# Attention pipeline of a fused attention and feed-forward kernel: transposes one step behind the scores, value products two, and fills regrouped

## The chip, the cores and the metric

The kernel runs on the 8 cores of one Trainium2 chip, each on 2 of 16 sequences (4096 tokens). Nothing is exchanged between cores. The metric is the device time of the slowest core in microseconds.

## The reference

One layer: attention with residual and layer norm, then a feed-forward part with ternary weights and 8-bit activations, again with residual and layer norm. Cut to what matters:

```python
qkv = x @ qkv_w + qkv_b                       # x (16, 2048, 1024) f32
q, k, v = jnp.split(qkv, 3, axis=-1)          # 16 heads of 64
local = _local_attention(heads(q), heads(k), heads(v))   # each query sees the 128 before it
pooled = x.reshape(B, nlat, chunk, D).mean(axis=2)       # 64 latent tokens of 32
rq = x @ rq_w + rq_b;  rkv = pooled @ rkv_w + rkv_b      # 4 latent heads of 64
lat_out = softmax(rq rk^T / 8, earlier chunks only) @ rv
remote = lat_out @ rout_w + rout_b
gate = sigmoid(local @ gl_w + remote_h @ gr_w)
mixed = gate * local + (1.0 - gate) * remote_h
x = layernorm(x + mixed @ out_w + out_b)
gate = silu(bitlinear(x, w_gate)); up = bitlinear(x, w_up)
x = layernorm(x + bitlinear(gate * up, w_down))
```

## The kernel before

Each engine has a program written out by hand; they meet at semaphores. The first part is attention, the second the feed-forward part, which the diff does not touch.

Attention is cut into 16 units of 256 tokens (NU = 16). A unit has 8 score steps: two query blocks g of 128 tokens, four quarters of the heads each. All engines loop over v (the unit whose steps run) and over j = 0 to 7, with s = 8v + j. In a step TensorE first does the scores of s (t_scores, L493, PSUM banks 0 and 1), the transposes of the probabilities of s-2 (t_trans, bank 2) and the value products of s-3 (t_pv, bank 3). Behind them come the fills, products that need no step of their own: the projections q, k, v of unit v+1 (four products each, 16 or 8 matmuls), its latent queries rq; the latent keys and values rkv and latent scores ls of unit v; and for unit v-1 the transposed latent probabilities at, their product lpv, the four products r to the model's width, the transposed local output lt, the four gate products g and the output products o (o2 and o3 one v later). x are the transposes of the input of unit v+2.

FILL (L49) lists the fills in this order, as (kind, part, unit against v). A fill takes the next of the banks 4 to 7 in turn; t_bank (L425) waits until the fill four places earlier has been evacuated (fill_before). So the list decides which evacuation each fill waits for, and the loops of TensorE, VectorE and ScalarE must follow it.

The other engines in a step: VectorE takes the row maximum of the scores in v_max (it copies the older keys' scores over the masked half of the window first, L864, then L867) and normalises the value products into localQ (v_nrm, L878 and L886); between them and the next step it evacuates k (L895), v (L905), rq, rkv, r (L978), does the latent softmax' parts and the mix (v_mix: L988 and L991, four pieces), and adds the output products to the residual (L1017). ScalarE copies the transposes out (a_pt, L1370), takes the exponentials (a_exp, L1362, four pieces), and evacuates q (L1351), the latent probabilities (a_at, L1391), lpv (L1398), lt (L1378), x (L1343), and takes the tanh of the gate (a_th, L1404). GpSimd masks the transposed probabilities into the two halves of the window (g_sel, L1569 and L1571), and subtracts for the mix (g_diff, L1544, four pieces).

The scores of s wait for the exponentials of s-1, as they share their banks. P has three slots, PTm and the maxima have two.

Beside this the feed-forward weights are prepared: in steps 0 to 47 their absolute values are summed, two pieces a step (VectorE every fourth piece, L1022, ScalarE the rest, L1412); at step 50 TensorE adds the sums (t_mean); from step 52 on GpSimd (L1554) and ScalarE (L1419) quantise them, four pieces in three steps, and ScalarE's queue stores them.

Of the kernel before, what the change touches and what calls it, by code (L numbers as in the profile page):

```python
# [25 lines left out]
NS = 8 * NU  # L26
# [7 lines left out]
NCH = 96  # L34
# [3 lines left out]
for _i in range(1, NTILE):  # L38
# [154 lines left out]
def build_program():  # L193
# [446 lines left out]
    def tensor_attention(e):  # L640
        e.wait_ge(sm["c_in"], 10 * 16)
        e.wait_ge(sm["v_setup"], 1)
        for v in range(-2, NU + 2):
            now, new, old = 0 <= v < NU, 0 <= v + 1 < NU, 0 <= v - 1 < NU
            last = 0 <= v - 2 < NU
            for j in range(8):
# [17 lines left out]
                if j == 1:  # L664
                    if new:
                        t_qk(e, "q", v + 1, 1)
                        t_qk(e, "q", v + 1, 2)
                    if old:
                        t_lpv(e, v - 1)
                if j == 2:  # L670
                    if new:
                        t_qk(e, "q", v + 1, 3)
# [3 lines left out]
                    if now:  # L676
                        t_rkv(e, v)
                if j == 3:
# [4 lines left out]
                    if new:  # L683
                        t_rq(e, v + 1)
                        t_qk(e, "k", v + 1, 0)
                if j == 4:
# [3 lines left out]
                    if new:  # L690
                        t_qk(e, "k", v + 1, 1)
                        t_qk(e, "k", v + 1, 2)
                if j == 5:
                    if new:
                        t_qk(e, "k", v + 1, 3)
# [3 lines left out]
                    if new:  # L699
                        t_v(e, v + 1, 0)  # L700
                if j == 6 and new:
                    t_v(e, v + 1, 1)
                    t_v(e, v + 1, 2)
                if j == 7:
                    if new:
                        t_v(e, v + 1, 3)
# [336 lines left out]
    def vector_attention(e):  # L1043
# [3 lines left out]
        for v in range(-2, NU + 2):  # L1047
            now, new, old = 0 <= v < NU, 0 <= v + 1 < NU, 0 <= v - 1 < NU
            last = 0 <= v - 2 < NU
            for j in range(8):  # L1050
# [5 lines left out]
                if 0 <= s - 3 < NS:  # L1056
                    v_nrm(e, s - 3)
# [8 lines left out]
                if j == 2:  # L1066
# [3 lines left out]
                    if now:  # L1070
                        v_rkv(e, v)
                if j == 3:
                    if now:
                        v_lsub(e, v)
                    if new:
                        v_rq(e, v + 1)
                        v_k(e, v + 1, 0)
# [583 lines left out]
```

## Time and profile before

| | us |
|---|---|
| runs of the kernel before: median (lowest to highest of 3) | 2458.67 (2389.76 to 2530.65) |
| profiled execution | 2387.58 |
| its span, slowest core | 2386.0 |
| spans of the 8 cores | 2368.1 to 2386.0 |

| engine | busy us | share of the span |
|---|---|---|
| TensorE | 2139.2 | 90% |
| VectorE | 1684.6 | 71% |
| ScalarE | 758.6 | 32% |
| GpSimd | 448.2 | 19% |

The span is that from the first to the last instruction of the slowest core in one profiled execution; the first feed-forward product starts at 993.8 us in it. Busy shares are averages over attention and the feed-forward part, which have different limits.

### The profile page before, as it was taken

Reading aid. Unit: us, or ns where it says so; the run is one execution under the profiler, and the core shown is the slowest. Engines: PE = TensorE matmul, PEld = TensorE weight load, DVE = VectorE, ACT = ScalarE, POOL = GpSimd, SP = SyncE. Lnnn points to the kernel's source line nnn. Section 1 sums busy time; section 2 is a strip of 40 time slices with the busy share of each in tenths; the row PEclk is TensorE's granted clock in tenths of the full one; section 3 lists DMA queues with packets and bytes.
Section 4 is the critical chain, followed back from the end, with each engine's and each line's share of the span. In section 5 each row is a group of like instructions: output and inputs, shape, how many; then the busy total and the mean of one; then the engine's idle time right before and its main releaser. Section 6 shows DMA issues by size and latency. Waiting matters only on the chain.

```text
span 2386.0 us, 42432 instructions; the slowest of 8 cores (2368.1 to 2386.0 us)
## 1 busy us (share of the span) xinstructions
PE 2139.2 (90%) x13474; PEld 1151.5 (48%) x13474; DVE 1684.6 (71%) x2862; ACT 758.6 (32%) x1474; POOL 448.2 (19%) x576
## 2 busy tenths in 40 slices
PE   3788888989999965498999999999999999999997
PEld 2456655656666642144444444444444444444443
DVE  3778787877877784466885875875866866828864
ACT  1466665666667661121210210211201201201100
POOL 1033332555555561000000000000000000000001
PEclk9899999999999987699999999999999999999998
DMA  9866665455666542322243332332332332322312
GB/s 286 219 195 203 196 213 185 139 182 169 192 191 194 190 154 102 144 92 106 89 163 121 132 133 97 126 140 106 133 135 98 141 140 89 124 73 105 124 71 106
DMA packets 91685, 345.76 MB, mean 145 GB/s; under 512 B 10704, under 2 KB 23376, under 8 KB 77136
## 3 DMA queue, kind: packets, MB, share of 16 engines
q1 hardware_dynamic: 63504, 285.83, 35.0%
q10 hardware_dynamic: 23040, 46.15, 5.1%
q0 software_dynamic: 4928, 11.08, 2.9%
q8 instruction: 117, 1.92, 0.3%
q14 instruction: 96, 0.79, 0.1%
HBM read 291.18 MB, written 62.91 MB: 148 GB/s over the span
## 4 chain that ended last, share of the span: by engine, by line
PE 71%; DVE 7%; ACT 5%; issue 5%; DVEq 5%; DMA 5%; ACTq 1%; POOL 0%; SPq 0%; POOLq 0%
PE ps L748 32%; PE ps L797 19%; PE ps L452 6%; PE ps L627 4%; DMA slab<-tff 2%; PE ps L463 2%; ACT P L1362 2%; DVEq L990 1%; DVE pm L1225 1%; DVEq L866 1%; PE ps L529 1%; DVEq L1226 1%; ACT qT L1351 1%; PE ps L547 1%; PE ps L474 1%
## 5 line engine op out<-in xcount | busy, mean ns | idle before, releaser
L748 PE MATMUL ps<-xqT,ring 128*128 128x512 bf16 x4096 | 895.6, 380 | 9.2 <-DVE inner L1199 7.8
L748 PEld LDWEIGHTS ps<-xqT,ring 128*128 128x128 fp8e4 x4096 | 399.7, 98 | 491.2 <-issue 20.1
L1498 ACT ACTIVATE sg<-ps,mcols 128x512 f32<-128x512 f32 x256 | 175.9, 687 | 1061.4 <-PE ps L748 995.4
L797 PE MATMUL ps<-ring,q 128*128 128x512 fp8e4 x2048 | 445.4, 379 | 1.6 <-ACT xqT L1480 1.6
L797 PEld LDWEIGHTS ps<-ring,q 128*128 128x128 bf16 x2048 | 200.0, 98 | 241.4 <-issue 4.3
L1199 DVE TENSOR_TENSOR inner<-sg,ps 128x512 f32<-128x512 f32 x256 | 175.3, 685 | 183.2 <-PE ps L748 181.2
L1225 DVE TENSOR_REDUCE pm<-inner 128x512 f32<-128x2048 f32 x56 | 206.3, 3685 | 2.7 <-DVE inner L1199 2.4
L1362 ACT ACTIVATE P<-ps,nmax 128x128 bf16<-128x128 f32 x512 | 146.2, 374 | 146.4 <-DVE nmax L867 146.0
L1174 DVE TENSOR_TENSOR qt<-inner,sxbc 128x512 f32<-128x512 f32 x256 | 175.5, 686 | 3.8
L452 PE MATMUL ps<-xhT,wk 128*128 128x256 bf16 x1024 | 137.5, 297 | 39.2 <-ACT th L1404 33.7
L1184 DVE TENSOR_SCALAR q<-qt 128x512 bf16<-128x512 f32 x256 | 107.8, 421 | 89.1 <-PE ps L797 89.0
L1608 POOL TENSOR_TENSOR ors<-omv,cols 128x1 f32<-128x1 f32 x32 | 13.1, 410 | 790.4 <-DVE omv L1283 790.4
L1569 POOL TENSOR_SCALAR_AFFINE_SELECT PTm<-PT 128x512 bf16<-128x512 bf16 x120 | 78.7, 656 | 366.6 <-ACT PT L1370 366.4
L452 PEld LDWEIGHTS ps<-xhT,wk 128*128 128x128 bf16 x1024 | 106.8, 106 | 66.2 <-issue 46.5
L627 PE MATMUL ps<-wo,mixT 128*128 128x512 bf16 x512 | 125.3, 389 | 7.3 <-DVE mixT L991 7.1
L452 PE MATMUL ps<-xhT,wq 128*128 128x256 bf16 x1024 | 125.8, 282 | 3.1 <-DVE vT L905 1.8
L463 PE MATMUL ps<-wv,xhT 128*128 128x512 bf16 x512 | 119.5, 383 | 9.9 <-DVE wv L845 9.4
L1608 POOL TENSOR_TENSOR yrs<-ymv,cols 128x1 f32<-128x1 f32 x32 | 7.0, 219 | 594.8 <-DVE ymv L1125 594.8
L1554 POOL TENSOR_SCALAR slab<-slab,mcols 128x1024 f32<-128x1024 f32 x96 | 110.9, 1160 | 16.4 <-DMA slab<-tff 16.1
L452 PEld LDWEIGHTS ps<-xhT,wq 128*128 128x128 bf16 x1024 | 101.1, 101 | 20.3 <-issue 3.7
L1419 ACT ACTIVATE slab<-slab,cols 128x1024 fp8e4<-128x1024 f32 x96 | 109.9, 1179 | 0.0
L1370 ACT ACTIVATE PT<-ps 128x512 bf16<-128x512 bf16 x128 | 76.7, 599 | 86.4 <-PE ps L529 85.6
(151 smaller groups left out, 2490.2 us busy)
## 6 DMA issues: line engine op xcount, KB each, us to landing
slab<-tff SPq DMA_DIRECT2D x192, 512.0 KB, 5.4
ring<-tape SPq DMA_DIRECT2D x96, 1024.0 KB, 4.7
res<-xin SPq DMA_DIRECT2D x32, 512.0 KB, 5.2
y1d<-res SPq DMA_DIRECT2D x32, 512.0 KB, 6.3
ys<-y1d SPq DMA_DIRECT2D x32, 512.0 KB, 7.0
y1nd<-ys ACTq DMA_DIRECT2D x32, 512.0 KB, 2.9
yb<-y1nd SPq DMA_DIRECT2D x32, 512.0 KB, 6.8
yout<-yb ACTq DMA_DIRECT2D x32, 512.0 KB, 2.7
```

Source lines behind the costliest of these rows:

```text
L452: mm = e.matmul(pf(bk, j * 256, (j + 1) * 256), w[:, (och * 8 + k) * 128:(och * 8 + k + 1) * 128], xh(u, k), start=(k == 0), stop=(k == 7))
L463: mm = e.matmul(pf(bk), xh(u, k, g * 128, (g + 1) * 128), A("wv")[:, k * 1024 + h * 512:k * 1024 + (h + 1) * 512], start=(k == 0), stop=(k ...
L627: mm = e.matmul(pf(bk), A("mixT")[:, c * 256 + g * 128:c * 256 + (g + 1) * 128], A("wo")[:, c * 1024 + h * 512:c * 1024 + (h + 1) * 512], ...
L748: mm = e.matmul(pf(bs + og % 4), seg[:, ((og % 8) * 8 + k) * 128:((og % 8) * 8 + k + 1) * 128], A("xqT")[:, (i % 2) * 4096 + k * 512:(i % ...
L797: mm = e.matmul(pf(bk + t), A("q2")[:, kk * 512 + t * 128:kk * 512 + (t + 1) * 128], seg[:, (kk % 16) * 512:(kk % 16 + 1) * 512], start=(k ...
L1174: e.tensor_tensor(A("qt")[:, (c % 2) * 512:(c % 2 + 1) * 512], A("inner")[:, c * 512:(c + 1) * 512], A("sxbc"), ALU.mult).then_inc(sm["v_q ...
L1199: e.tensor_tensor(A("inner")[:, c * 512:(c + 1) * 512], A("sg")[:, (c % 2) * 512:(c % 2 + 1) * 512], pf(bank_s(i) + (2 * c + 1) % 4), ALU. ...
L1225: e.tensor_reduce(A("pm"), src, AX.X, ALU.max, apply_absolute_value=True)
L1362: op = e.activation(A("P")[:, o:o + 128], pf(n // 2, n % 2 * 128, n % 2 * 128 + 128), AF.Exp, bias=A("nmax")[:, (s % 2) * 4 + n:(s % 2) * ...
L1419: e.activation(A("slab8")[:, (k % 4) * 1024:(k % 4 + 1) * 1024], A("slab")[:, (k % 4) * 1024:(k % 4 + 1) * 1024], AF.Sign, bias=A("cols")[ ...
L1498: e.activation(A("sg")[:, (c % 2) * 512:(c % 2 + 1) * 512], pf(bank_s(i) + (2 * c) % 4), AF.Silu, scale=A("mcols")[:, 0:1]).then_inc(sm["a ...
L1554: e.tensor_scalar(w, w, A("mcols")[:, mcol:mcol + 1], MAGIC, ALU.mult, ALU.add).then_inc(sm["g_p2"], 1)
```

## The change

TensorE's transposes are those of s-1 instead of s-2 and its value products those of s-2 instead of s-3; a_pt, g_sel and v_nrm follow, and t_mean's wait count with them. FILL is regrouped: q3 moves from step 2 to step 1, where lpv is now the first fill; k0 goes to step 2, k1 to step 3, k2 and k3 to step 4, v0 and v1 to step 5, v2 and v3 to step 6, and step 7 has no projection left. On ScalarE the evacuation of lpv (step 1) and the four tanhs (step 4) move ahead of the step's exponentials. On VectorE the evacuations follow the fills; in step 5 the third mix piece goes ahead of the v evacuations.

```diff
 FILL = [[("o", 2, -2), ("o", 3, -2), ("q", 0, 1), ("at", 0, -1)],
-        [("q", 1, 1), ("q", 2, 1), ("lpv", 0, -1)],
-        [("q", 3, 1), ("r", 0, -1), ("r", 1, -1), ("r", 2, -1), ("r", 3, -1), ("rkv", 0, 0)],
-        [("lt", 1, -1), ("ls", 0, 0), ("rq", 0, 1), ("k", 0, 1)],
-        [("g", 0, -1), ("g", 1, -1), ("g", 2, -1), ("g", 3, -1), ("k", 1, 1), ("k", 2, 1)],
-        [("k", 3, 1), ("x", 0, 2), ("x", 1, 2), ("v", 0, 1)],
-        [("v", 1, 1), ("v", 2, 1)],
-        [("v", 3, 1), ("o", 0, -1), ("o", 1, -1), ("lt", 0, 0)]]
+        [("lpv", 0, -1), ("q", 1, 1), ("q", 2, 1), ("q", 3, 1)],
+        [("r", 0, -1), ("r", 1, -1), ("r", 2, -1), ("r", 3, -1), ("rkv", 0, 0), ("k", 0, 1)],
+        [("lt", 1, -1), ("ls", 0, 0), ("rq", 0, 1), ("k", 1, 1)],
+        [("g", 0, -1), ("g", 1, -1), ("g", 2, -1), ("g", 3, -1), ("k", 2, 1), ("k", 3, 1)],
+        [("x", 0, 2), ("x", 1, 2), ("v", 0, 1), ("v", 1, 1)],
+        [("v", 2, 1), ("v", 3, 1)],
+        [("o", 0, -1), ("o", 1, -1), ("lt", 0, 0)]]
...
-        e.wait_ge(sm["v_nrm"], NCH // 2 + 2 - 3)
+        e.wait_ge(sm["v_nrm"], NCH // 2 + 2 - 2)
...
-                if 0 <= s - 2 < NS:
-                    t_trans(e, s - 2)
+                if 0 <= s - 1 < NS:
+                    t_trans(e, s - 1)
                 if s == NCH // 2 + 2:
                     t_mean(e)
-                if 0 <= s - 3 < NS:
-                    t_pv(e, s - 3)
+                if 0 <= s - 2 < NS:
+                    t_pv(e, s - 2)
...
-                if 0 <= s - 3 < NS:
-                    v_nrm(e, s - 3)
+                if 0 <= s - 2 < NS:
+                    v_nrm(e, s - 2)
...
                 if j == 5:
-                    if new:
-                        v_k(e, v + 1, 3)
                     if v == -1:
                         for n in range(9, len(STAGED)):
                             v_cast(e, n)
+                    if old:
+                        v_mix(e, v - 1, 2)
                     if new:
                         v_v(e, v + 1, 0)
-                    if old:
-                        v_mix(e, v - 1, 2)
+                        v_v(e, v + 1, 1)
...
-                if 0 <= s - 2 < NS:
-                    a_pt(e, s - 2)
+                if 0 <= s - 1 < NS:
+                    a_pt(e, s - 1)
+                if j == 1 and old:
+                    a_lpv(e, v - 1)
+                if j == 4 and old:
+                    for i in range(4):
+                        a_th(e, v - 1, i)
                 if 0 <= s < NS:
                     a_exp(e, s)
...
-                if j == 1:
-                    if new:
-                        a_q(e, v + 1, 1)
-                        a_q(e, v + 1, 2)
-                    if old:
-                        a_lpv(e, v - 1)
-                if j == 2 and new:
-                    a_q(e, v + 1, 3)
+                if j == 1 and new:
+                    for i in range(1, 4):
+                        a_q(e, v + 1, i)
                 if j == 3 and old:
                     a_lt(e, v - 1, 1)
-                if j == 4:
-                    if now:
-                        a_lexp(e, v)
-                    if old:
-                        for i in range(4):
-                            a_th(e, v - 1, i)
+                if j == 4 and now:
+                    a_lexp(e, v)
...
-                if 0 <= s - 2 < NS:
-                    g_sel(e, s - 2)
+                if 0 <= s - 1 < NS:
+                    g_sel(e, s - 1)
```

The loops of TensorE and VectorE issue the moved fills and their evacuations in the new order, unchanged in themselves.

## Rows read from the trace of the kernel before

**Rows 1.** The page's head: span and instructions of the profiled execution.

```profile
span 2386.0 us, 42432 instructions; the slowest of 8 cores (2368.1 to 2386.0 us)
```

**Rows 2.** Windows view: length, then busy us of each engine, clock, DMA share, GB/s.

```profile
430.00:860.00 430.00, 391.48 (x3621) 264.40 (x3620) 343.26 (x709) 283.11 (x575) 245.10 (x270) 0.98 0.58 183
...
994.00:2386.00 1392.00, 1357.71 (x6464) 625.56 (x6462) 960.05 (x1404) 201.50 (x284) 58.15 (x120) 0.99 0.31 114
```

**Rows 3.** TensorE's waits from 130 to 430 us: who for whom, sum, times, longest.

```profile
PE ps L452 <- ACT th L1404: 15.3, 6, 2.8
PE ps L602 <- ACT qT L1351: 11.3, 5, 2.6
```

**Rows 4.** The same from 430 to 860 us.

```profile
PE ps L452 <- ACT th L1404: 18.4, 8, 3.0
PE ps L602 <- ACT qT L1351: 10.0, 8, 1.8
```

**Rows 5.** Chain of waits in order of time: start, length, what.

```profile
152.42 5.32 PE ps L452 x32
...
428.25 5.32 PE ps L452 x32
...
787.57 5.32 PE ps L452 x32
```

**Rows 6.** TensorE's timeline over one late unit: start, length, line, count, idle before.

```profile
707.38 0.23 PE L517 MATMUL ps<-kT,qT 64*128 64x128 bf16 x2
...
714.14 0.23 PE L517 MATMUL ps<-kT,qT 64*128 64x128 bf16 x2
...
714.96 3.65 PE L452 MATMUL ps<-xhT,wq 128*128 128x256 bf16 x32
...
718.76 0.23 PE L517 MATMUL ps<-kT,qT 64*128 64x128 bf16 x2
...
724.60 0.60 PE L602 MATMUL ps<-latoT,wrout 128*128 128x256 bf16 x4 [1.81 <-ACT qT L1351]
...
731.67 0.39 PE L512 MATMUL ps<-kT,qT 64*128 64x256 bf16 x4
...
736.51 5.32 PE L452 MATMUL ps<-xhT,wk 128*128 128x256 bf16 x32 [2.15 <-ACT th L1404]
...
747.03 0.39 PE L512 MATMUL ps<-kT,qT 64*128 64x256 bf16 x4
...
759.34 0.39 PE L512 MATMUL ps<-kT,qT 64*128 64x256 bf16 x4
```

**Rows 7.** VectorE's timeline over the same unit.

```profile
719.38 0.09 DVE L861 MEMSET ps<- 1x2 f32 x2 [2.34 <-PE ps L519]
...
722.03 1.89 DVE L978 SCALAR_TENSOR_TENSOR hr<-ps,bcols 128x512 bf16<-128x512 f32 x3 [0.37 <-PE ps L602]
...
736.37 0.97 DVE L988 SCALAR_TENSOR_TENSOR d<-th,d 128x512 f32<-128x512 bf16 x1 [1.81 <-ACT th L1404]
...
739.99 0.69 DVE L895 TENSOR_TENSOR kT<-ps,bcols 128x512 bf16<-128x512 f32 x1 [1.09 <-PE ps L452]
```

**Rows 8.** ScalarE's timeline over the same unit.

```profile
714.81 0.60 ACT L1391 ACTIVATE lattnT<-ps 128x512 bf16<-128x512 bf16 x1
...
735.65 2.07 ACT L1404 ACTIVATE th<-ps 128x512 bf16<-128x512 f32 x4
...
744.49 1.14 ACT L1362 ACTIVATE P<-ps,nmax 128x128 bf16<-128x128 f32 x4 [1.25 <-DVE nmax L867]
```

**Rows 9.** GpSimd's timeline over the same unit.

```profile
734.52 5.38 POOL L1544 TENSOR_TENSOR d<-localT,hr 128x512 f32<-128x512 bf16 x4
```

**Rows 10.** TensorE's timeline at steps 4 and 6 of an early unit.

```profile
262.78 5.08 PE L452 MATMUL ps<-xhT,wk 128*128 128x256 bf16 x32 [2.80 <-ACT th L1404]
...
273.16 0.39 PE L512 MATMUL ps<-kT,qT 64*128 64x256 bf16 x4
```

**Rows 11.** VectorE's timeline at the same place.

```profile
263.19 1.49 DVE L988 SCALAR_TENSOR_TENSOR d<-th,d 128x512 f32<-128x512 bf16 x1 [2.42 <-POOL d L1544]
```

More of the change, by code:

```diff
@@ L664, in tensor_attention @@
                 if j == 1:
+                    if old:
+                        t_lpv(e, v - 1)
                     if new:
@@ L667, in tensor_attention @@
                         t_qk(e, "q", v + 1, 2)
-                    if old:
-                        t_lpv(e, v - 1)
+                        t_qk(e, "q", v + 1, 3)
                 if j == 2:
-                    if new:
-                        t_qk(e, "q", v + 1, 3)
                     if old:
@@ L677, in tensor_attention @@
                         t_rkv(e, v)
+                    if new:
+                        t_qk(e, "k", v + 1, 0)
                 if j == 3:
@@ L684, in tensor_attention @@
                         t_rq(e, v + 1)
-                        t_qk(e, "k", v + 1, 0)
+                        t_qk(e, "k", v + 1, 1)
                 if j == 4:
@@ L690, in tensor_attention @@
                     if new:
-                        t_qk(e, "k", v + 1, 1)
                         t_qk(e, "k", v + 1, 2)
+                        t_qk(e, "k", v + 1, 3)
                 if j == 5:
-                    if new:
-                        t_qk(e, "k", v + 1, 3)
                     if v + 2 < NU:
@@ L700, in tensor_attention @@
                         t_v(e, v + 1, 0)
+                        t_v(e, v + 1, 1)
                 if j == 6 and new:
-                    t_v(e, v + 1, 1)
                     t_v(e, v + 1, 2)
+                    t_v(e, v + 1, 3)
                 if j == 7:
-                    if new:
-                        t_v(e, v + 1, 3)
                     if old:
@@ L1071, in vector_attention @@
                         v_rkv(e, v)
+                    if new:
+                        v_k(e, v + 1, 0)
                 if j == 3:
@@ L1076, in vector_attention @@
                         v_rq(e, v + 1)
-                        v_k(e, v + 1, 0)
+                        v_k(e, v + 1, 1)
                 if j == 4:
@@ L1081, in vector_attention @@
                     if new:
-                        v_k(e, v + 1, 1)
+                        v_k(e, v + 1, 2)
                     if old:
@@ L1085, in vector_attention @@
                     if new:
-                        v_k(e, v + 1, 2)
+                        v_k(e, v + 1, 3)
                 if j == 5:
-                    if new:
-                        v_k(e, v + 1, 3)
                     if v == -1:
@@ L1092, in vector_attention @@
                             v_cast(e, n)
+                    if old:
+                        v_mix(e, v - 1, 2)
                     if new:
                         v_v(e, v + 1, 0)
-                    if old:
-                        v_mix(e, v - 1, 2)
+                        v_v(e, v + 1, 1)
                 if j == 6:
@@ L1100, in vector_attention @@
                     if new:
-                        v_v(e, v + 1, 1)
                         v_v(e, v + 1, 2)
+                        v_v(e, v + 1, 3)
                 if j == 7:
@@ L1105, in vector_attention @@
                         v_lp(e, v)
-                    if new:
-                        v_v(e, v + 1, 3)
                     if old:
```

2 lines of the change are left out of this document (removed).

## The prediction

> **What bounds the kernel now.** I read the page first. The profiled execution spans 2386.0 us [rows 1] (2387.6 us as a run) and falls in three parts: attention up to about 940 us, a hand-over to 994 us, the feed-forward part after it. The diff touches attention alone, so the last 1392 us [rows 2] stay. The runs shown have a median of 2458.67 us and a lowest of 2389.76 us; the sum below is made against 2387.6 us.
>
> The windows view comes next: from 430 to 860 us TensorE is busy 391 of 430 us and VectorE 343 [rows 2]. The reader is to see that the two are near each other: what TensorE no longer waits for, VectorE must keep up with. The waits of TensorE say what it waits for [rows 3, 4]: the k projections for the tanh (L452 behind ACT th), 15.3 us over 130 to 430 and 18.4 us after, and the fourth latent output product for the evacuation of q3 (L602 behind ACT qT), 11.3 and 10.0 us. The chain of waits in order of time has the k1/k2 pair of a unit (a unit is the 8 steps j0 to j7 of one v) at 152.42, 428.25 and 787.57 us [rows 5]: 5 units of 55.2 us, then 7 of 51.3 us. In the earlier ones ScalarE and VectorE also sum the weights. Last I read the timelines of one late unit on each engine [rows 6 to 9], and the same place in an early one [rows 10, 11].
>
> **The two waits removed.** At j4 the k pair starts at 736.51 after 2.15 us of idle time, and its 32 matmuls take 5.32 us, where the q pair, also 32, takes 3.65 us at 714.96 [rows 6]: the clock fell to its lower level behind that wait, which costs another 1.7 us. The pair's bank is freed by a tanh, and the tanhs stand behind this step's exponentials (735.65, [rows 8]). The diff puts them ahead of a_exp. The new first tanh then starts when its gate product is done, two or more products before k2 is due, so wait and slow matmuls (3.8 us) go. The four tanhs take 2.07 us [rows 8] and delay the exponentials to about 4.7 us after the step's start; the step's TensorE work is 6.05 us, so that hides. At j2 the fourth r product waits 1.81 us (724.60, [rows 6]), 10.0 / 8 = 1.25 us on average [rows 4]. With q3 moved to j1 this goes too.
>
> **The distance.** Scores of s already wait for the exponentials of s-1 (one score bank pair), so transposes of s-1 behind them are ready at once, as those of s-2 were. From a transpose to its value product it is one step before and after; ScalarE's copy and GpSimd's selects between them stay in the same slot. P has three slots, PTm two, and v_nrm moves with the products. I cost this at nothing in the loop. No DMA moves past another on SP or GpSimd; g_sel keeps its place ahead of g_diff, g_xb and g_lp. At the drain one step goes: I put 2 us on it (between 0 and one short step, 4.6 us from 714.14 to 718.76, [rows 6]), nearer the low end, since the hand-over after it depends on mixes and stores.
>
> **The walk through a late unit, from its j0 at 0.** In the trace that is 707.38; the next unit starts at 759.34 [rows 6], 51.96 later. A step costs 0.82 us ahead of its fills (714.14 to 714.96, [rows 6]); a fill of 16 matmuls costs 1.75 us.
> - j0: unchanged, 6.76 us.
> - j1: was 4.62 us (714.14 to 718.76). It gains q3, 1.75, and its first fill, lpv, now wants lattnT, which ended at 714.81 + 0.60 = 715.41 [rows 8], where the fill could start at 714.96: a new wait of 0.5. j2 starts at 13.65.
> - j2: r comes first, then rkv, which needs the bank of r0. VectorE starts on the scores 0.62 us after they start (719.38) and is free for r0 after its maximum and normalisation, some 2.9 us after the step's start; its first hr takes 0.69 us, a bit over a third of 1.89 [rows 7]. TensorE has done 0.82 + 1.75 by 2.57 and waits until 3.65: a new wait of 1.1. With rkv 1.35 and k0 1.75 j3 starts at 20.4. VectorE's new k0 evacuation ends as the next scores do, so it hides here.
> - j3: unchanged, 5.3. j4 starts at 25.7; it was 24.3 (731.67). TensorE is 1.4 us later, since one more fill stands ahead.
> - j4: 0.82 + 1.75 + 3.5 = 6.05. j5 starts at 31.75; it was about 34.4.
> - j5: now the chain that decides is another. g_diff's first piece is ready (5.38 / 4 = 1.35 after 734.52, [rows 9]) 4.2 us after j4 starts, so v_mix 0 starts at 30.0; it was 29.0 (736.37). From there VectorE does mix 0, k, mix 1, k and only then the maximum of j5. The exponentials started 8.1 us after the mix (744.49), of which 1.1 was a wait for k1 (before 739.99, [rows 7]) that goes; with their 1.14 us scores of j6 can start at 38.2. Another unit has longer mixes there; I take 38.2 to 39.8. It was 39.65 (747.03).
> - j6: 5.1 as before (ScalarE's x copies, slab pieces and exponentials are its chain). j7 starts at 43.3 to 44.9.
> - j7: was 7.2; v3 is gone, so 5.4. The next unit starts at 48.7 to 50.3, middle 49.5, against 51.96 (759.34).
>
> So this unit wins 2.4 us; it had 0.56 us more wait at r than the average, so I take 1.8 us. Eight units: 14.4 us. Where the removed 5 us (3.8 + 1.25) go: 1.6 to the two new waits, the rest mostly to j5 and j6, where TensorE waits for v_k 3 and then for the maximum behind two mixes. That is the stall's new place.
>
> **Early units.** There v_mix 0 (263.19, [rows 11]) already waits for GpSimd's difference, not for the tanh, and scores of j6 follow it by 9.97 us (273.16, [rows 10]). Two weight sums on ScalarE keep the tanh late, so part of the 2.80 us wait stays. The gain is step 7's 1.75 less j4's lateness of 1.4, 0.4 at least, and at most the 2.4 of the late unit; I take 1.0, below the middle because VectorE has another sum in every second step. Five units: 5 us.
>
> Sum: 14.4 + 5 + 2 = 21.4 us. 2387.6 - 21.4 = **2366 us**, 0.9% faster. With 0.4 and 2.4 us a unit as bounds over 13 units the gain is 5 to 33 us with the drain's 0 to 2: 2354 to 2382, the likeliest case's own range.
>
> **A page on the mix.** Mix 0's first operation takes 0.97 us at 736.37 while GpSimd subtracts [rows 7, 9]. The Trainium skill, SBUF — State Buffer, "Who interferes with whom", says that a VectorE instruction with two SBUF inputs is blocked for the whole of a GpSimd instruction that reads SBUF. By that, if every operation of mixes 0 and 1 met a piece of 1.35 us, j6 would be some 2 us later per unit and the gain near nothing; by the row it is a part of this.
>
> **Rivals.**
> - *All of it is won*: VectorE's slack takes the mixes in, and no new wait arises. Waits 15.3 + 11.3 + 18.4 + 10.0 = 55 us [rows 3, 4] and 11 slow pairs of 1.7 us, 19 us, go: 2387.6 - 74 = 2314 us. For it: VectorE idles 20% of the late stretch [rows 2]. Against: the order in its queue puts mixes ahead of the maximum.
> - *All is given back*: the chain v_mix to maximum to exponentials sets the unit, and j4's lateness moves it. The unit stays: 2385 us, within 10 of it.
> - *Slower, the clock*: TensorE gets four waits of 0.5 to 1.5 us where it had two. If behind each the clock falls as it does behind the tanh wait, 1.7 us each, a unit costs 6.8 us more, less 1.8 won: 5 us, over 13 units 65 us: 2453 us. It passes 2% (48 us) from 3.7 us a unit, more than three of four waits followed by slow matmuls. Against: behind the 1.81 us at 724.60 the 4 matmuls take 0.60 us [rows 6], the full rate.
>  The Trainium skill, TensorE: Matmul & The Clock Gate, "A second HAM failure mode: psum-queue depth-cycling", tells of just such short idle times between groups that make the clock swing; no row here shows it behind waits this short.
>
> **Chances.** Forecast 0.45 (2354 to 2382), given back 0.27, all won 0.13, slower by the clock 0.06, and 0.09 for something between the forecast and all won. This kernel's measurement tells about 2% from no change, 48 us. Faster by over 2%: 0.15; within: 0.78; slower: 0.07. The range reaches down to 2330, past which only the case of all won lies, and up to 2450, to the clock's rival; executions of one kernel here already differ from 2389.76 to 2530.65, and part of that can fall on this number.
>
> **What would show it.** Right: no wait of L452 for th in the late units and a k pair of about 3.6 us; the wait of L602 for qT gone; new waits of about 0.5 (lpv for lattnT) and 1.1 us (rkv for hr) a unit; TensorE waiting at j5 and j6 for kT and P; units of about 49.5 us late and 54 early. Wrong: a late unit under 48 us (VectorE's chain was no bound) or over 51 (given back); matmuls at the lower clock behind waits near 1 us; value products waiting for PTm, which would mean that the distance costs something.

## The result and the profile after

The changed kernel takes 0.9969 of the time before, 95% interval 0.9959 to 0.9979: 0.3% faster, some 7 us of 2390 (its median is 2384.5 us). The forecast was 2366 us, 0.9% faster. By 2% the two are the same. The medians of both kernels also hold executions in a slower state of the chip; all ratios here leave these out.

The head of the changed kernel's page:

```profile
span 2383.5 us, 42432 instructions; the slowest of 8 cores (2369.2 to 2383.5 us)
```

The windows view, columns as in [rows 2]:

```profile
430.00:860.00 430.00, 385.87 (x3592) 256.91 (x3592) 347.21 (x709) 283.94 (x575) 247.06 (x269) 0.99 0.64 183
...
994.00:2386.00 1392.00, 1355.15 (x6462) 624.91 (x6460) 959.90 (x1404) 201.83 (x284) 58.15 (x120) 0.99 0.34 114
```

The feed-forward part is as it was. In the late stretch TensorE is busy 386 us instead of 391 us: it does the same work with less of it at the lower clock (granted clock 0.99, it was 0.98). VectorE's 347 us were 343 us. TensorE's waits from 130 to 430 us, which answer to [rows 3]:

```profile
PE ps L512 <- ACT P L1359: 13.0, 8, 2.0
PE ps L486 <- DVE hr L976: 5.5, 5, 1.4
PE ps L452 <- ACT th L1401: 5.5, 5, 1.3
PE ps L463 <- DVE kT L893: 4.6, 10, 0.7
```

And from 430 to 860 us, for [rows 4]:

```profile
PE ps L512 <- ACT P L1359: 13.0, 15, 1.2
PE ps L463 <- DVE kT L893: 12.2, 11, 1.2
PE ps L486 <- DVE hr L976: 10.0, 8, 2.4
PE ps L590 <- ACT lattnT L1388: 3.7, 8, 0.6
PE ps L547 <- DVE vT L903: 2.2, 3, 0.7
PE ps L627 <- DVE mixT L989: 1.9, 2, 1.0
PE ps L452 <- ACT th L1401: 0.5, 1, 0.5
```

The wait for the tanh fell from 18.4 to 0.5 us in the late stretch and that for q3 is gone. In their place stand six others, none of which had 3 us of its own before except the one for P (7.1 us): the seven shown sum to 43.5 us, where TensorE's waits of this stretch summed to 37.0 us before. So the gain here is the clock: the k pair no longer runs slowly, while the time spent waiting did not shrink.

The late unit that answers to the one of [rows 6], from TensorE's timeline (the slowest core is now core 7):

```profile
708.07 0.23 PE L517 MATMUL ps<-kT,qT 64*128 64x128 bf16 x2
...
714.84 0.23 PE L517 MATMUL ps<-kT,qT 64*128 64x128 bf16 x2
...
716.25 0.38 PE L590 MATMUL ps<-lattnT,rvbd 128*128 128x256 bf16 x2 [0.44 <-ACT lattnT L1388]
...
721.81 0.23 PE L517 MATMUL ps<-kT,qT 64*128 64x128 bf16 x2
...
725.62 1.03 PE L486 MATMUL ps<-wrv,poolT 128*128 128x256 bf16 x8 [1.09 <-DVE hr L976]
...
728.74 0.23 PE L517 MATMUL ps<-kT,qT 64*128 64x128 bf16 x2
...
734.03 0.39 PE L512 MATMUL ps<-kT,qT 64*128 64x256 bf16 x4
...
736.55 3.66 PE L452 MATMUL ps<-xhT,wk 128*128 128x256 bf16 x32
740.14 0.39 PE L512 MATMUL ps<-kT,qT 64*128 64x256 bf16 x4
...
745.09 1.89 PE L463 MATMUL ps<-wv,xhT 128*128 128x512 bf16 x8 [1.20 <-DVE kT L893]
747.81 0.39 PE L512 MATMUL ps<-kT,qT 64*128 64x256 bf16 x4 [0.84 <-ACT P L1359]
...
752.40 0.39 PE L512 MATMUL ps<-kT,qT 64*128 64x256 bf16 x4
...
757.91 0.39 PE L512 MATMUL ps<-kT,qT 64*128 64x256 bf16 x4
```

The step lengths, from the start of the scores of one step to the next, for the unit before that the prediction walked, for this unit and the forecast of it, and for two more:

| us | j0 | j1 | j2 | j3 | j4 | j5 | j6 | j7 | unit |
|---|---|---|---|---|---|---|---|---|---|
| before, unit at 707 | 6.8 | 4.6 | 7.6 | 5.3 | 10.1 | 5.3 | 5.1 | 7.2 | 52.0 |
| forecast | 6.8 | 6.9 | 6.75 | 5.3 | 6.05 | 6.4 to 8.0 | 5.1 | 5.4 | 48.7 to 50.3 |
| after, unit at 708 | 6.8 | 7.0 | 6.9 | 5.3 | 6.1 | 7.7 | 4.6 | 5.5 | 49.8 |
| after, unit at 758 | 6.8 | 7.0 | 6.9 | 5.3 | 6.1 | 7.7 | 5.4 | 6.1 | 51.2 |
| after, unit at 656 | 6.8 | 7.0 | 6.9 | 5.3 | 6.3 | 8.0 | 5.2 | 6.2 | 51.7 |

So the walk foretold its own unit within 0.3 us of its middle. The other units went another way. The late ones are units 7 to 14; cut like the steps above, at the first scores, they take (medians over the 8 cores; the last row counts the cores on which the k pair ran at the lower clock before):

| us | 7 | 8 | 9 | 10 | 11 | 12 | 13 | 14 |
|---|---|---|---|---|---|---|---|---|
| before | 50.9 | 51.7 | 51.9 | 51.8 | 50.4 | 51.8 | 51.1 | 50.5 |
| after | 51.2 | 54.8 | 50.2 | 51.3 | 51.7 | 49.9 | 51.2 | 50.8 |
| e5, the change without its regrouping | 49.9 | 51.1 | 50.1 | 49.9 | 50.4 | 49.9 | 49.9 | 50.8 |
| cores with a slow k pair before | 5 | 4 | 4 | 8 | 1 | 2 | 5 | 4 |

The walked unit is 12. It wins 1.9 us, unit 9 wins 1.7 and unit 10 0.5; units 7, 13 and 14 stay within 0.3 us, unit 11 loses 1.3, and unit 8, the first of the second sequence, loses 3.1.

The whole of attention, cut at the latent scores (L567) in step 3 of each unit, medians over the 8 cores of one profiled execution each; early are the four units ahead of the one with the mean of the sums, late the eight behind it:

| us | first latent scores at | unit 1 | early 4 | with the mean | late 8 | last | latent scores to last output product | to the first feed-forward product |
|---|---|---|---|---|---|---|---|---|
| before | 95.4 | 45.7 | 218.0 | 55.9 | 411.3 | 47.8 | 61.0 | 52.2 |
| after | 100.5 | 44.5 | 214.6 | 57.3 | 410.1 | 45.8 | 59.1 | 53.4 |

The late units gave 1.2 us in all, where 14.4 were forecast, and the start lost 5.1 us, where the forecast had no term.

### The profile page after: what moved, and what is told of

The parts are those of the page before. It is cut to its first block, busy times and chain, and to the rows that moved or that the text cites. A ratio compares the mean times of both kernels' runs of the same rounds, so it can differ in the third digit from the quotient of the medians.

```text
span 2383.5 us, 42432 instructions; the slowest of 8 cores (2369.2 to 2383.5 us)
## 1 busy us (share of the span) xinstructions
PE 2136.3 (90%) x13474; PEld 1142.4 (48%) x13474; DVE 1686.2 (71%) x2862; ACT 762.0 (32%) x1474; POOL 451.9 (19%) x576
## 4 chain that ended last, share of the span: by engine, by line
PE 72%; DVE 8%; DVEq 5%; issue 5%; DMA 5%; ACT 2%; POOL 1%; ACTq 0%; SPq 0%; POOLq 0%
PE ps L746 32%; PE ps L795 19%; PE ps L452 6%; PE ps L627 5%; DMA slab<-tff 2%; DVEq L988 2%; DVE d L986 1%; PE ps L463 1%; DVEq L864 1%; DVE pm L1222 1%; PE ps L474 1%; PE ps L602 1%; PE ps L529 1%; PE ps L512 1%; DVEq L1223 1%
## 5 line engine op out<-in xcount | busy, mean ns | idle before, releaser
L1562 POOL TENSOR_SCALAR_AFFINE_SELECT PTm<-PT 128x512 bf16<-128x512 bf16 x120 | 84.0, 700 | 361.6 <-ACT PT L1367 361.6
L463 PE MATMUL ps<-wv,xhT 128*128 128x512 bf16 x512 | 124.9, 395 | 21.4 <-DVE kT L893 16.8
L452 PE MATMUL ps<-xhT,wk 128*128 128x256 bf16 x1024 | 125.2, 280 | 16.5 <-ACT th L1401 6.0
L452 PE MATMUL ps<-xhT,wq 128*128 128x256 bf16 x1024 | 120.7, 278 | 4.3 <-DVE vT L903 3.0
L452 PEld LDWEIGHTS ps<-xhT,wk 128*128 128x128 bf16 x1024 | 100.8, 100 | 36.2 <-issue 22.1
L862 DVE COPY_PREDICATED ps<-newer,ps 128x256 f32<-128x256 uint8 x256 | 96.6, 422 | 5.2 <-PE ps L512 0.3
## 6 DMA issues: line engine op xcount, KB each, us to landing
ys<-y1d SPq DMA_DIRECT2D x32, 512.0 KB, 10.1
```

What stands on the lines that cost most here:

```text
L452: mm = e.matmul(pf(bk, j * 256, (j + 1) * 256), w[:, (och * 8 + k) * 128:(och * 8 + k + 1) * 128], xh(u, k), start=(k == 0), stop=(k == 7))
L463: mm = e.matmul(pf(bk), xh(u, k, g * 128, (g + 1) * 128), A("wv")[:, k * 1024 + h * 512:k * 1024 + (h + 1) * 512], start=(k == 0), stop=(k ...
```

## The experiments

The ratios are to the kernel before; the last columns come from the same table of stretches. Every kernel keeps the whole computation.

| run | ratio, interval | first latent scores | early 4 | late 8 | all units |
|---|---|---|---|---|---|
| before | 1 | 95.4 | 218.0 | 411.3 | 778.1 |
| the change | 0.9969 (0.9959 to 0.9979) | 100.5 | 214.6 | 410.1 | 772.5 |
| e1, distance alone | 0.9984 (0.9974 to 0.9993) | 98.3 | 217.6 | 410.1 | 778.0 |
| e2, regrouping alone | 1.0014 (1.0004 to 1.0024) | 100.0 | 212.7 | 419.4 | 780.9 |
| e3, tanh first alone | 0.9961 (0.9947 to 0.9975) | 97.6 | 216.9 | 401.7 | 770.8 |
| e4, the change, start mended | 0.9967 (0.9954 to 0.9980) | 97.7 | 214.6 | 410.2 | 771.5 |
| e5, e3 with the distance | 0.9958 (0.9944 to 0.9973) | 98.4 | 216.8 | 400.8 | 770.8 |
| e6, e5, second mix piece later | 0.9884 (0.9866 to 0.9903) | 97.9 | 210.7 | 394.4 | 754.3 |
| e7, e5, q3 evacuated first | 0.9912 (0.9898 to 0.9926) | 98.9 | 212.7 | 395.5 | 759.0 |
| e8, e6 and e7 | 0.9835 (0.9820 to 0.9851) | 99.4 | 205.1 | 388.2 | 742.8 |
| e9, the change, second mix piece later | 0.9956 (0.9943 to 0.9968) | 100.4 | 209.5 | 409.8 | 767.1 |
| e10, e8, weight sums later | 0.9798 (0.9784 to 0.9811) | 94.9 | 200.5 | 387.2 | 738.0 |
| e11, the change, quantisation one step later | 0.9985 (0.9976 to 0.9995) | 100.0 | 214.7 | 414.6 | 777.3 |
| e12, e9, start mended | 0.9948 (0.9932 to 0.9963) | 97.3 | 209.6 | 410.0 | 767.4 |

### The change in its parts

**e1, the shorter distance alone**, on the kernel before:

```diff
-                if 0 <= s - 2 < NS:
-                    t_trans(e, s - 2)
+                if 0 <= s - 1 < NS:
+                    t_trans(e, s - 1)
...
-                if 0 <= s - 3 < NS:
-                    t_pv(e, s - 3)
+                if 0 <= s - 2 < NS:
+                    t_pv(e, s - 2)
```

with v_nrm, a_pt, g_sel and t_mean's count along.

> The kernel before with the shorter distance alone (transposes at 1 step, value products at 2; groups and ScalarE's order as before). Theory A (the distance costs nothing in the loop, and drops a step from the drain): units as before (51.5 us late, 55 early), the stretch from the last latent scores to the last output product 1 to 2 us shorter, in all 0 to 3 us faster (ratio 0.999 to 1.000). Theory B (the distance costs: masks or value products late, and that ate the gain of the regrouping): 5 to 15 us slower, with waits of L547 for PTm.

Measured 0.9984, 3.8 us (1.7 to 6.2 by the interval), a little above the named 0 to 3. The units are 778.0 us instead of 778.1 and the drain, from the last latent scores to the last output product, is 59.2 instead of 61.0 us. Theory A holds: nothing in the loop, a step less at the end.

**e2, the regrouping alone**: the changed kernel with the distances of before, and the tanhs and latoT behind the exponentials.

```diff
-                if j == 4 and old:
-                    for i in range(4):
-                        a_th(e, v - 1, i)
                 if 0 <= s < NS:
                     a_exp(e, s)
```

> The regrouped fills alone: distances 2 and 3 as before, tanh and latoT behind the exponentials as before. Theory A: j4 comes 1.4 us later, the tanh wait stays, the start loses some 5 us by v_k 0 behind the casts: slower than before by 5 to 20 us. Theory B (the regrouping wins and the distance eats it): faster than the changed kernel, by 5 us or more.

Measured 1.0014, 3.3 us slower: theory A's sign, its size below what it named. The early units gain 5 us and the late ones lose 8.

**e3, the tanhs first, nothing else**, on the kernel before:

```diff
+                if j == 4 and old:
+                    for i in range(4):
+                        a_th(e, v - 1, i)
                 if 0 <= s < NS:
                     a_exp(e, s)
...
                 if j == 4:
                     if now:
                         a_lexp(e, v)
-                    if old:
-                        for i in range(4):
-                            a_th(e, v - 1, i)
```

> The kernel before with the four tanhs ahead of the exponentials in step 4, and nothing else. Theory A (the chain from g_diff over mix, maximum and exponentials sets steps 4 to 6, and here step 4 is not late): the k pair runs at 3.65 us with no wait, mix 0 starts 0.4 us earlier in late units, units 0.5 to 2 us shorter late and 0 to 1 early: 8 to 20 us faster than before. Theory C (TensorE's wait for the tanh is hidden by the mix chain in every unit): within 3 us of before, the wait reappearing at L463 for kT or L512 for P.

Measured 0.9961, 9.3 us. Late units go from 411.3 to 401.7 us, 1.2 us each; early ones hardly change (218.0 to 216.9 us), where the mix waits for GpSimd's difference and not for the tanh ([rows 11]). This one edit brings as much as the whole change.

**e5, tanhs first and the shorter distance**, the two diffs above together; so all of the change but the regrouping (and latoT's move, which belongs to it).

> The kernel before with the tanhs first and the shorter distance, without the regrouping. Theory A (the two add up: 0.9961 and 0.9984; the regrouping is a loss): 0.9945 of before, some 13 us faster than it and 6 us faster than the changed kernel, step 4 some 1.4 us earlier in the unit than there. Rival (the distance needs the regrouping to pay): as the tanhs alone, 0.996.

Measured 0.9958; the two did not add in full (0.9945 was expected), it is the rival's 0.996, and the interval overlaps that of the change, so the total doesn't say that the regrouping costs. The stretches do: against e5 the change wins 2.2 us in the four early units, 2.1 in the first, 0.8 in the one with the mean and 1.7 in the last, and loses 9.3 us in the late ones and 2.1 at the start. By the table above 3.7 us of the loss fall on unit 8 alone, and 1.3 to 1.4 each on units 7, 10, 11 and 13. Which part of the regrouping costs it, the fills moved ahead of step 4 or the new waits for lattnT and hr, no run takes apart. TensorE's waits of e5 from 430 to 860 us on core 4:

```profile
PE ps L512 <- ACT P L1362: 15.5, 17, 3.4
PE ps L463 <- DVE kT L895: 13.0, 9, 2.5
```

### The start

[rows 1 to 11] hold nothing of the first 100 us, and the prediction none of it. TensorE's timeline of core 2, before, in the prologue:

```profile
41.68 1.91 PE L452 MATMUL ps<-xhT,wk 128*128 128x256 bf16 x16 [2.71 <-DVE wk L845]
44.52 1.91 PE L452 MATMUL ps<-xhT,wk 128*128 128x256 bf16 x16 [0.94 <-DVE wk L845]
```

These k products start as their weights come. After the change, TensorE's timeline of the same core:

```profile
49.01 7.49 PE L452 MATMUL ps<-xhT,wk 128*128 128x256 bf16 x48 [5.16 <-DVE kT L893]
```

And VectorE's:

```profile
46.83 1.23 DVE L843 CAST wk<-stage 128x2048 bf16<-128x2048 f32 x1 [1.18 <-DMA stage<-tk]
47.97 0.68 DVE L893 TENSOR_TENSOR kT<-ps,bcols 128x512 bf16<-128x512 f32 x1
...
57.22 4.63 DVE L843 CAST wv<-stage 128x2048 bf16<-128x2048 f32 x4
```

Now k0 stands ahead of rq and k1 takes the bank of k0. VectorE evacuates k0 behind all nine first casts, at 47.97, so k1 to k3 start at 49.01, run 7.49 us (at the lower clock in part), and the casts of wv, behind k3, start at 57.22. **e4** puts the last three of the nine casts behind the evacuation of k0:

```diff
-        for n in range(9):
+        for n in range(6):
             v_cast(e, n)
...
                 if j == 3:
...
                         v_rq(e, v + 1)
+                    if v == -1:
+                        for n in range(6, 9):
+                            v_cast(e, n)
+                    if new:
                         v_k(e, v + 1, 1)
```

> The changed kernel with the casts of the last three wk pieces behind the evacuation of the first k product in the prologue (they stood ahead of it). Theory A (k1 takes the bank of k0, whose evacuation stood behind all nine casts, and the casts of wv stood behind k3): k1 and k2 start as their weights arrive, at about 42 and 45 us, the first latent scores come 4 to 5 us earlier, the whole 4 to 5 us faster than the changed kernel (about 0.995 of before). Rival: the load of the weights sets the start, and only the order in the trace moved: within 1 us of the changed kernel.

TensorE of e4 on core 2:

```profile
45.80 5.40 PE L452 MATMUL ps<-xhT,wk 128*128 128x256 bf16 x48 [2.19 <-DVE wk L843]
```

The products start 3.2 us earlier, at 45.80 and not at the named 42, and the first latent scores come at 97.7 instead of 100.5 us, 2.8 us where theory A named 4 to 5. The total, 0.9967, can't be told from the change's 0.9969, where 0.995 was named. Three kernels with the prologue order of before (e1, e3, e5) have the scores at 97.6 to 98.4 us (e6 to e8 and e10 at 94.9 to 99.4), the four with the regrouped one (the change, e2, e9, e11) at 100.0 to 100.5, so the 95.4 of [rows 1]'s execution was an early one: of the 5.1 us some 2 to 3 are the regrouping's. **e12** adds the same edit to e9 (told of below, the change with its second mix piece later):

> The changed kernel with both the later second mix piece and the casts of the last wk pieces behind the first k evacuation. The two touch different stretches, so their gains should add: e9's, and 2 to 3 us more by an earlier start (first latent scores at 97 to 98 us instead of 100.5). If the start's gain was noise, it is e9's time within 1 us.

Its first latent scores are at 97.3 us against 100.4 and its ratio 0.9948 against 0.9956, which is 1.9 us with overlapping intervals. The earlier start is shown twice in the traces; that it reaches the end is likely and not shown.

### The chain of steps 4 to 6

VectorE of the changed kernel, in the unit above:

```profile
738.21 1.49 DVE L986 SCALAR_TENSOR_TENSOR d<-th,d 128x512 f32<-128x512 bf16 x1 [0.94 <-POOL d L1537]
739.77 1.49 DVE L989 SCALAR_TENSOR_TENSOR mixT<-hr,d 128x512 bf16<-128x512 bf16 x1
...
741.78 1.04 DVE L986 SCALAR_TENSOR_TENSOR d<-th,d 128x512 f32<-128x512 bf16 x1
742.89 1.45 DVE L989 SCALAR_TENSOR_TENSOR mixT<-hr,d 128x512 bf16<-128x512 bf16 x1
...
745.68 0.69 DVE L865 TENSOR_REDUCE nmax<-ps 128x4 f32<-128x512 f32 x1
```

The two mix pieces stand ahead of the maximum of step 5 (745.68), and the exponentials and the scores of step 6 behind it. **e6** moves one of them, on e5:

```diff
                 if j == 4:
                     if old:
                         v_mix(e, v - 1, 0)
                     if new:
                         v_k(e, v + 1, 1)
-                    if old:
-                        v_mix(e, v - 1, 1)
                     if new:
                         v_k(e, v + 1, 2)
                 if j == 5:
+                    if old:
+                        v_mix(e, v - 1, 1)
                     if new:
                         v_k(e, v + 1, 3)
```

> e5 with the second mix piece on VectorE moved from step 4 behind the maximum and normalisation of step 5 (ahead of the k3 evacuation). Theory A (mix pieces ahead of the maximum of step 5 set when step 6 can start): the wait of L512 for P at step 6 falls away, step 5 is 5.3 to 6.5 us instead of 7.7 in late units; k3 and with it later fills are evacuated 1.4 us later against the maximum; units 0.5 to 1.5 us shorter, 7 to 20 us faster than e5. Rival (VectorE is simply full, order does not matter): within 3 us of e5, the wait coming back at steps 6 or 7.

Measured 0.9884, 18 us below e5, 6.4 us of it in the late units and 6.1 in the four early ones. Step 5 of late units is 5.3 us instead of 7.4 to 7.9, and step 6 gives part of it back (6.5 us and more). The wait for P did not fall away, as theory A had it; that for kT halves against e5:

```profile
PE ps L512 <- ACT P L1362: 17.0, 13, 3.4
...
PE ps L463 <- DVE kT L895: 6.1, 5, 1.9
```

**e7**, q3 evacuated ahead of the exponentials, on e5:

```diff
+                if j == 2 and new:
+                    a_q(e, v + 1, 3)
                 if 0 <= s < NS:
                     a_exp(e, s)
...
-                if j == 2 and new:
-                    a_q(e, v + 1, 3)
```

> e5 with the evacuation of q3 ahead of the exponentials of step 2 on ScalarE. Theory A (step 4's place in the unit sets the chain of steps 4 to 6, so what is saved ahead of it is kept): the wait of L602 for qT (1.3 us late, 2.2 us early) goes, step 2 is 6.0 to 6.6 us instead of 6.6 to 9.3, units 1 to 2 us shorter, 12 to 25 us faster than e5. Rival (VectorE's backlog eats it at steps 3 to 5): within 3 us of e5.

Measured 0.9912, 11 us below e5, a little under the named 12 to 25. Step 2 of late units, 6.6 to 7.6 us before, is 5.7 to 6.6 us, steps 4, 6 and 7 stay, and step 5 grows on some cores (8.8 instead of 7.7 us at the median of unit 10): some two thirds of what is saved ahead of step 4 are kept (late units are 0.6 us shorter on average, step 2 0.9 to 1.0). This fits the change's loss, where step 4 was made later.

**e8**, both, the diffs of e6 and e7 on e5:

> e5 with both the q3 evacuation first and the later second mix piece. Theory A: the two gains add, 20 to 40 us faster than e5, late units of 47.5 to 49 us, near TensorE's own work of 45.5. Rival (VectorE full): no better than the better of the two.

Measured 0.9835, 29 us below e5: 18 and 11 add up. VectorE is not the bound by its amount of work.

**e9**, the second mix piece later in the changed kernel:

```diff
                 if j == 4:
...
-                    if old:
-                        v_mix(e, v - 1, 1)
                     if new:
                         v_k(e, v + 1, 3)
...
                     if old:
+                        v_mix(e, v - 1, 1)
                         v_mix(e, v - 1, 2)
```

> The changed kernel with the second mix piece on VectorE moved from step 4 behind the maximum and normalisation of step 5. Theory A (in the changed kernel too the mix pieces ahead of the maximum set step 5): step 5 goes from 7.7 to about 6 us late and from 8.5 to 6.6 early, the waits of L463 for kT and L512 for P shrink, as in the same move on the kernel without the regrouping (17 us there): 12 to 20 us faster than the changed kernel, 0.989 to 0.992 of before. Rival (here the later step 4 leaves no room, and the third mix and two v evacuations behind take it back at step 6 or 7): within 5 us of the changed kernel.

Theory A failed here. Early units gain 5.1 us in all, late ones 0.3. TensorE's waits of e9 from 430 to 860 us on core 4:

```profile
PE ps L512 <- ACT P L1358: 24.0, 10, 3.2
...
PE ps L463 <- DVE kT L893: 1.4, 2, 1.1
```

Step 5 is 5.4 us (about 6 was named) and the wait for kT almost gone, but that for P is 24.0 us, at the end of step 6, which is 6.5 to 7.2 us. That much is as in e6: between the maxima of steps 5 and 6 VectorE does two mix pieces and two evacuations in both, 6.7 us (from 731.16 to 737.88 in e9, from 721.73 to 728.46 in e6, core 4). The difference is step 7. In four of the eight late units (9, 11, 12, 14) it takes 6.8 to 7.3 us, where the change has 5.3 to 6.2: it begins with o0, which needs mix 3, with no v3 ahead of it as a cover, and o0 then waits and runs in part at the lower clock (TensorE of e9, core 4):

```profile
742.35 2.65 PE L627 MATMUL ps<-wo,mixT 128*128 128x512 bf16 x8 [0.67 <-DVE mixT L989]
```

Mix 3 is late here because its first operation, at 739.15, takes 2.29 us, held up by two quantisation pieces of GpSimd's (738.67, 2.21 us; the last section has the rule). So the same edit is worth 18 us in one order of fills and 3 in the other, by the ratios; the units of the change get 5.4 us shorter with it, those of e5 16.5.

### Why late units differ

**e11** starts the quantisation at step 53 instead of 52:

```diff
-P2_0 = 52
+P2_0 = 53
```

> The changed kernel with the quantisation pieces starting one step later (step 53), so that each step has the number of pieces of the one before it. Theory A (late units differ, 49.8, 51.3, 51.7 us in turn, by where in the unit the steps with two pieces fall): the same three lengths, one or two units along; the total within 3 us of the changed kernel. Rival (the lengths belong to the units, not to the pieces): the lengths stay in the same units.

The late units of the change are 49.8, 53.4, 52.7, 50.2, 51.3, 51.7, 49.8, 51.3 us, and those of e11 are 49.7, 53.8, 55.7, 51.3, 51.7, 49.9, 51.2, 51.3: cut at the latent scores, as in the table of stretches, and from the fourth on the lengths sit one unit earlier. They go by where the steps with two pieces fall, as theory A had it. The total rose by 4 us, a bit over the named 3, since one unit (unit 8, 57.8 us by the cut at the first scores, 54.8 in the change) met a dearer place; in it o0 waits for the mix and its matmuls run at the lower clock (TensorE of e11, core 4):

```profile
550.51 3.57 PE L627 MATMUL ps<-wo,mixT 128*128 128x512 bf16 x8 [3.40 <-DVE mixT L989]
```

The second and third, 53.4 and 52.7 us, have another cause beside it. They share unit 8, the start of the second sequence, where in each of its first four steps VectorE clears half of the window in two memsets of 128x256 (0.55 us) and, for the first block, does one more operation on the reciprocals (L879, 0.49 us in step 2), both ahead of the evacuations. TensorE of the changed kernel there:

```profile
517.07 1.03 PE L486 MATMUL ps<-wrv,poolT 128*128 128x256 bf16 x8 [2.42 <-DVE hr L976]
...
518.34 3.30 PE L452 MATMUL ps<-xhT,wk 128*128 128x256 bf16 x16
...
546.87 0.39 PE L512 MATMUL ps<-kT,qT 64*128 64x256 bf16 x4 [1.24 <-ACT P L1359]
...
549.10 3.33 PE L627 MATMUL ps<-wo,mixT 128*128 128x512 bf16 x8 [1.03 <-DVE mixT L989]
```

rkv waits 2.42 us for hr, where it waits 1.09 us in the other units, and k0 behind it takes 3.30 us instead of 1.91 (1.9 to 3.5 on the 8 cores). Step 2 of unit 8 is 9.4 us, where the order of e5, with q3 ahead of the r products, has 7.1. The prediction had no term for it; it is the dearest place of the regrouping.

**e10** asks what is left in the early units. On e8, ScalarE's sums of steps 1 and 3 are done at the end of steps 2 and 4:

```diff
-                if 0 <= s < NCH // 2:
-                    for k in (2 * s, 2 * s + 1):
+                if 0 <= s < NCH // 2 and j not in (1, 3):
+                    for k in range(2 * s - (2 if j in (2, 4) else 0), 2 * s + 2):
                         if k % 4 != 0:
                             a_p1(e, k)
```

> e8 with ScalarE's weight-sum pieces of steps 1 and 3 done at the end of steps 2 and 4 (first 48 steps only). Theory A (in early units the waits of L452 for th, 1.2 us, and L602 for qT, 1.2 us, come from two pieces of 1.3 us ahead of them on ScalarE): both waits go and the early units go from 51.2 to 48.5 to 50 us: 5 to 13 us faster than e8. Rival (VectorE is the bound in early units, having a sum in every second step): early units stay at 51 us, the wait for P at step 6 takes over.

Measured 0.9798, 9 us below e8. The four early units go from 205.1 to 200.5 us and the first latent scores come 4.5 us earlier in its execution, which may be scatter (with one order of the prologue, before has 95.4 and e1 98.3). An early unit is 50.1 us, a little over the named 48.5 to 50. TensorE's waits from 130 to 350 us name neither th nor qT any more; the longest is:

```profile
PE ps L512 <- ACT P L1362: 14.8, 6, 5.3
```

This is the fastest kernel of the study, 2341.9 us against 2391.5 us by the medians.

## Why the prediction was off

The direction was right, and so were most steps of the walk. The size was not: 21.4 us were forecast and about 7 measured. The term that failed is the one for the late units, 14.4 us, in its two steps: "The two waits removed", which charged every unit with a slow k pair, and the multiplication of one walked unit by eight. The gain still lies in the range of 5 to 33 us, by terms that happen to cancel: the start lost 2 to 3 us and the first and last unit won 3.2, and neither was in the sum.

- *The tanh wait.* Right that it goes: the k pair at 736.55 takes 3.66 us with no wait, as forecast, and e3 shows the gain alone, 9.6 us in the late units.
- *The slow k pair, 1.7 us in each unit.* Mis-sized. On core 4 before, two late units have the same wait and not the same matmuls:

```profile
479.31 3.65 PE L452 MATMUL ps<-xhT,wk 128*128 128x256 bf16 x32 [2.24 <-ACT th L1404]
...
633.94 5.32 PE L452 MATMUL ps<-xhT,wk 128*128 128x256 bf16 x32 [2.25 <-ACT th L1404]
```

  Of the 64 late pairs of the 8 cores 33 ran slowly (5.2 to 6.5 us) and 31 at the full rate, so the pairs held 0.9 us a unit and not 1.7. And a unit with a fast pair is only 0.2 to 1.7 us shorter than the same unit with a slow one. The prediction's own count for the rival "all of it is won", 11 slow pairs in the 14 units up to 860 us, was at odds with 3.8 us in every unit.
- *The distance costs nothing and drops 2 us at the drain.* Right: e1, 1.8 us.
- *New waits of 0.5 for lattnT and 1.1 for hr.* Right: 3.7 / 8 = 0.46 and 10.0 / 8 = 1.25 us. The rows show 1.09 at 725.62; the mean holds the 2.42 us of unit 8.
- *j4 1.4 us later, j5 then 6.4 to 8.0 us.* Right in the walked unit: 1.7 us later, and 7.7.
- *"Eight units: 14.4 us."* This step failed. It took one unit as the measure of eight, with a correction for r alone. Measured is 1.2 us. The walked unit has one of the longest lengths before and the shortest after (51.8 and 49.9; the means are 51.4 and 51.3 by the cut at the latent scores), because the steps with two quantisation pieces fell well for the new order in it (e11). In the units 10, 11 and 13 step 6 is 0.6 to 0.8 us and step 7 0.6 to 0.7 us longer, and unit 8 loses 3.1 us at the start of the second sequence.
- *Step 7 gives back 1.75 us.* Only in part. Where e5 and the change can be laid side by side, steps 1 and 2 take 11.2 and 13.9 us (units at 749 and 758), 2.7 more: q3, lpv's and rkv's waits in, r's wait of 0.8 out. Step 7 takes 7.4 and 6.1, 1.3 less. The unit is 1.4 us longer with the regrouping. In the pair at 700 and 708 the two cancel.
- *The early units, 5 us.* Four of them and the one with the mean went from 273.9 to 271.9 us, 2 us, at the lower bound of 0.4 us a unit.
- *A term that was not there.* The start, 2 to 3 us by e4 and e12. The first groups of the prologue are governed by the same list, and the casts stand in VectorE's queue among the evacuations.
- *A gain that was not named*: the first and the last unit, 1.2 and 2.0 us.

Two of the signs of being wrong that the prediction names were met: five of the eight late units are over 51 us, and matmuls ran at the lower clock behind a wait near 1 us (549.10 above).

With the two single executions laid side by side these stretches sum to 5.1 - 1.2 - 3.4 + 1.4 - 1.2 - 2.0 - 1.9 + 1.2 = -2.0 us; the ratio says 7. The two executions themselves took 2387.6 and 2385.0 us, so the stretches agree with them; the one before was 2 to 3 us quicker than its kernel usually is (2390.0 us, the median of the executions before that e1's ratio uses), and the start is where it shows (95.4).

The page on the mix: the Trainium skill (SBUF — State Buffer, "Who interferes with whom") calls the ports that VectorE and GpSimd share an exclusive lock, and by that mixes 0 and 1 were to be slower. The trace agrees, in full. In the unit shown their four operations take 1.49, 1.49, 1.04 and 1.45 us, 5.5 in all, where 0.68 and 0.69 us is what such operations take with GpSimd still, and GpSimd's subtractions stand beside them:

```profile
736.88 5.39 POOL L1537 TENSOR_TENSOR d<-localT,hr 128x512 f32<-128x512 bf16 x4
```

The 0.97 us of [rows 7], which the prediction read as a part of the block, is of this kind too: that operation met only the end of a subtraction. In the walked unit before the four took 0.97, 1.48, 0.95 and 0.69 us, 4.1 in all, so the lock costs this unit 1.4 us more after the change, inside the range that the prediction gave j5. Over all pieces L986 and L989 are busy 134.9 us where they were 132.3, so the change added little to it as a whole: it is not what ate the gain. Of the rivals, the one that all is given back came nearest, by another way: not the chain but the fills moved ahead of it. No lasting swing of the clock of the kind that the Trainium skill (TensorE: Matmul & The Clock Gate, "A second HAM failure mode: psum-queue depth-cycling") describes set in: the granted clock of the late stretch rose to 0.99. Slow matmuls behind short waits came at single places, one of which the last section tells of.

## What to carry to other kernels

When an edit has several parts, price each on its own: one moved instruction group here (e3) was worth the whole change, and the regrouping beside it gained some 7 us in the other units and lost 9 in the late ones. A unit walked tells that unit; before it is multiplied, walk the longest and the shortest kind too, on more than one core, and the places that come once: the prologue and the start of a sequence, which the same lists govern. A slow stretch seen behind one wait is to be counted over all such waits before it is priced. Look in the vector engine's queue for work that nobody waits for soon standing ahead of work that the next step waits for: moving one mix piece behind one maximum gave 18 us, and the sign and size of such a move depend on what stands in the steps after it.

## What the runs showed of the hardware

**The same wait was followed by either clock.** At 549.10 above, the 8 matmuls of o0 take 3.33 us behind a wait of 1.03 us, with another of 1.24 us less than 3 us ahead of it. Core 0 of the same execution has the same two waits in the same unit, and the full rate:

```profile
542.72 1.89 PE L627 MATMUL ps<-wo,mixT 128*128 128x512 bf16 x8 [1.03 <-DVE mixT L989]
```

Of the 8 cores three are slow there (3.3 to 3.6 us) and five are not. With the k pairs of before, 33 slow of 64 behind waits of 2.15 to 2.96 us, this says that a wait of 1 to 3 us puts what follows at risk of the lower clock and doesn't decide it; what decides is not shown. The prediction had taken full-rate matmuls behind one wait of 1.81 us as a sign that such waits are free, and those of 5.32 us behind one of 2.15 us as a price that is always paid; neither held.

**VectorE's mix waits for the end of GpSimd's instruction.** The operations of the mix read two operands from SBUF. GpSimd's timeline of the changed kernel has the issue of the input's load, and behind it a quantisation piece:

```profile
701.22 0.78 POOL L1528 DMA_DIRECT2D xb<-xin  x1
702.05 1.13 POOL L1547 TENSOR_SCALAR slab<-slab,mcols 128x1024 f32<-128x1024 f32 x1
```

VectorE's timeline has the second operation of mix 3 at the same time:

```profile
701.89 1.83 DVE L989 SCALAR_TENSOR_TENSOR mixT<-hr,d 128x512 bf16<-128x512 bf16 x1
```

And TensorE's has o0 behind it:

```profile
703.87 1.89 PE L627 MATMUL ps<-wo,mixT 128*128 128x512 bf16 x8 [0.84 <-DVE mixT L989]
```

The operation takes 1.83 us, where 0.69 us is usual, and o0 waits 0.84 us for it. It ends at 703.72, 0.54 us after the piece (703.18). That is the pattern everywhere: on the 8 cores of the changed kernel 627 operations of the mix start while a GpSimd instruction runs (382 subtractions, 133 maskings, 112 quantisation pieces), and every one ends 0.53 to 0.55 us after that instruction; the 316 that meet none take 0.68 or 0.69 us. GpSimd pays too: its subtraction takes 1.15 us alone and 1.60 where it comes behind such an operation. The load's issue is not the cause: operations that meet an issue and no piece take at most 0.97 us, and in e9 operations of 2.3 us meet pieces and no issue. So where GpSimd's pieces fall against the mix sets how long the mix takes, which may be one way in which the steps with two quantisation pieces make units differ; no run tries it by itself.
